# Expert outputs added onto the tokens' rows in memory by the indirect DMA, in place of stored halves that a later stage adds up

**Profiler page.** One profiled execution on the slowest core, in us unless ns is written; L12 is line 12 of the kernel. 1 busy time (PEld: TensorE's weight loads), 2 busy tenths in 40 slices (PEclk: granted clock), 3 DMA queues, 4 the chain that ended last, 5 costly groups with the idle time before them and its releaser, 6 DMA issues. The chain is left out here.

```text
span 860.2 us, 26975 instructions
## 1 busy us (share of the span) xinstructions
PE 713.1 (83%) x8818; PEld 579.4 (67%) x8819; DVE 517.2 (60%) x1827; ACT 480.2 (56%) x968; POOL 347.0 (40%) x406
## 2 busy tenths in 40 slices
PE   1589989931999999999788999986099999999960
PEld 1256666630888888888535777775078888888850
DVE  3499998952555555565256476676245555555534
ACT  0488766621666666666237687741066666666620
POOL 1564866565133333333431025567613333333330
PEclk9999999975999999999886799997599999999995
DMA  6135111112111111111152001111211111111117
GB/s 186 37 100 160 44 47 43 53 64 72 42 47 47 50 44 50 47 46 47 51 189 76 4 7 36 40 42 53 74 39 47 47 50 44 50 47 47 49 54 262
DMA packets 53547, 54.45 MB, mean 63 GB/s; under 512 B 8192, under 2 KB 43008, under 8 KB 53472
## 3 DMA queue, kind: packets, MB, share of 16 engines
q1 hardware_dynamic: 41024, 31.61, 13.2%
q0 software_dynamic: 8640, 18.11, 6.4%
q10 hardware_dynamic: 3808, 3.70, 1.3%
HBM read 29.51 MB, written 23.86 MB: 62 GB/s over the span
## 5 line engine op out<-in xcount | busy, mean ns | idle before, releaser
L1641 POOL DMA_INDIRECT expert_out<-moe_b_out,moe_b_place x71 | 68.1, 959 | 145.7 <-DVE moe_b_out L1797 145.7
L1641 POOL DMA_INDIRECT expert_out<-moe_a_out,moe_a_place x71 | 67.7, 954 | 145.4 <-DVE moe_a_out L1797 145.4
L1673 PE MATMUL wide<-wgu,moe_b_hi 128*128 x284 | 95.0, 415 | 0.0
L1673 PE MATMUL wide<-wgu,moe_a_hi 128*128 x284 | 94.3, 413 | 0.1
L1058 POOL DMA_INDIRECT routed<-stream,lb_place x64 | 62.1, 970 | 38.3 <-issue 15.4
L1689 PE MATMUL wide<-wd,moe_b_hidT 128*128 x568 | 75.4, 276 | 1.4 <-DVE moe_b_out L1797 0.7
L1689 PE MATMUL wide<-wd,moe_a_hidT 128*128 x568 | 75.3, 276 | 1.3 <-DVE moe_a_out L1797 0.7
L472 POOL DMA_INDIRECT routed<-stream,la_place x64 | 62.6, 978 | 27.7 <-issue 17.2
L1689 PEld LDWEIGHTS wide<-wd,moe_b_hidT 128*128 128x128 f32 x568 | 69.0, 192 | 2.3 <-issue 2.3
L1689 PEld LDWEIGHTS wide<-wd,moe_a_hidT 128*128 128x128 f32 x568 | 69.0, 192 | 2.0 <-issue 2.0
L1748 ACT ACTIVATE moe_b_glow<-wide 128x512 f32<-128x512 f32 x71 | 42.6, 600 | 44.3 <-PE wide L1673 44.3
(11 more groups left out here) (280 smaller groups left out, 1686.7 us busy)
## 6 DMA issues: line engine op xcount, KB each, us to landing
moe_a_rows<-routed SPq DMA_DIRECT2D x71, 67.0 KB
moe_b_rows<-routed SPq DMA_DIRECT2D x71, 67.0 KB
lb_outs<-expert_out SPq DMA_DIRECT2D x8, 512.0 KB
la_stage<-in_wg SPq DMA_DIRECT2D x8, 256.0 KB, 2.7
la_stage<-in_wu SPq DMA_DIRECT2D x8, 256.0 KB, 3.2
wd<-in_wd SPq DMA_DIRECT2D x8, 256.0 KB, 3.8
kept<-stream SPq DMA_DIRECT2D x8, 256.0 KB
lb_kept<-kept SPq DMA_DIRECT2D x8, 256.0 KB
```

The source lines that it names most:

```text
L1641: pool.indirect_dma_start(d.expert[:, :], bass.IndirectOffsetOnAxis(ap=place[s % 4][:, 0:1], axis=0), out[u][:, :], None).then_inc(stored[ ...
L1673: last = nc.tensor.matmul(ps[u][:, :], x[u][:, :], w(j, part), start=i == 0, stop=i == 2)
```

**Timings so far.**

| What | Value |
|---|---|
| device time, three runs | 864.16, 864.39, 855.99 us (median 864.16) |
| the profiled execution's own time | 862.0 us |
| its span in the profile | 860.2 us |
| TensorE matmuls, busy | 713.1 us, 83% |
| VectorE, ScalarE, GpSimd, busy | 517.2, 480.2, 347.0 us |
| mean granted TensorE clock | 0.924 of full speed |
| one expert scatter on GpSimd | 0.95 to 0.96 us, 71 in each expert stage |
| first to last expert scatter | 224.8 to 421.3 us, and 635.7 to 832.4 us |
| median issue to landing of an expert scatter | 2.2 us |
| DMA traffic | 54.45 MB, 63 GB/s over the span |

**Task.**

```python
x = x + attention_a(layernorm(x))          # blocks of 64 positions
x = x + ffn(layernorm(x))
x = x + attention_b(layernorm(x))          # across the 16 rows, toroidal bias
x = x + ffn(layernorm(x))

def ffn(x):
    logits = x @ Wr
    top_vals, top_idx = top_k(logits, 2)
    combine = sum(softmax(top_vals)[..., None] * one_hot(top_idx, 8))
    h = silu(x @ Wg[e]) * (x @ Wu[e])                   # for each expert e
    return sum_e combine[:, e] * (h @ Wd[e]) / sqrt(12)
```

**Patch.** The scatter of an expert stage adds its rows in memory: in stage (a) onto `kept`, in stage (b) onto the output tensor. Empty rows get a place beyond the tensor, which the bounds check skips. Two adds on the same row may not overlap. Within one expert's tiles no token appears twice, so a scatter waits for its predecessor only where the expert changes (and in steps 1 and 2), and otherwise for the one three steps earlier. The count to wait for is a third column of the step table, which GpSimd loads into a register in each step. The second attention layer reads `kept` alone and writes its own result to the output tensor as the base. The combining stage is gone.

```diff
@@ make_table
+    nc.vector.memset(k.table[:, :, 2], 1)
+    then(nc.vector.tensor_tensor(r.other, k.step_expert[0:1, 1:STEPS], k.step_expert[0:1, 0:STEPS - 1], ALU.not_equal))
+    nc.vector.scalar_tensor_tensor(k.table[:, 1:STEPS, 2], r.other, 16.0, k.const[0:1, C_AFTER + 1:C_END], ALU.mult, ALU.add)
...
@@ second_layer
-            def fetch_outs(c):
-                if c >= 2:
-                    sp.wait_ge(joined, c - 1)
-                sp.dma_start(outs[c % 2][:, :, :].rearrange("p t c -> p (t c)"), crossed(d.outputs, c, BATCH))\
-                    .then_inc(outs_loaded[c % 2], 16)
...
+            for c in range(QUADS):
+                sp.wait_ge(summed, c + 1)
+                for t in range(BATCH):
+                    sp.dma_start(crossed(d.out, c, BATCH)[:, :, t * D:(t + 1) * D], k.stream[:, c * BATCH + t, 0:D]).then_inc(based, 16)
...
-            def join(c):
-
-                dve.wait_ge(kept_loaded[c], 16)
-                dve.wait_ge(outs_loaded[c % 2], 16 * (c // 2 + 1))
-                tile = k.stream[:, c * BATCH:(c + 1) * BATCH, 0:D]
-                nc.vector.tensor_tensor(tile, kept[:, c, :, :], outs[c % 2][:, :, 0:D], ALU.add).then_inc(half_joined, 1)
-                dve.wait_ge(half_joined, c + 1)
-                nc.vector.tensor_tensor(tile, tile, outs[c % 2][:, :, D:2 * D], ALU.add).then_inc(joined, 1)
-
             def measure1(c):
                 u = c % 2
-                dve.wait_ge(joined, c + 1)
...
+                dve.wait_ge(loaded[c], 16)
...
@@ experts
+    total = (d.kept, d.out)[layer]
...
                 out_ready.wait(pool, n)
+                if 1 <= s < 3:
+                    pool.wait_ge(stored[1 - u], 16)
+                elif s >= 3:
+                    after = pool.value_load(k.table[0:1, bass.ds(n, 1), 2:3].rearrange("p a c -> p (a c)"),
+                                            min_val=16, max_val=16 * STEPS)
+                    pool.wait_ge(stored[1 - u], after)
                 settle(k, pool)
-                pool.indirect_dma_start(d.expert[:, :], bass.IndirectOffsetOnAxis(ap=place[s % 4][:, 0:1], axis=0),
-                                        out[u][:, :], None).then_inc(stored[u], 16)
+                pool.indirect_dma_start(total[:, :], bass.IndirectOffsetOnAxis(ap=place[s % 4][:, 0:1], axis=0),
+                                        out[u][:, :], None, bounds_check=TOKENS - 1, oob_is_err=False,
+                                        compute_op=ALU.add).then_inc(stored[u], 16)
...
-                nc.vector.scalar_tensor_tensor(place[v][:, :], rows[v][:, D + 1:D + 2], k.step_expert[:, bass.ds(n, 1)],
-                                               rows[v][:, D:D + 1], ALU.not_equal, ALU.add).then_inc(placed.sem, 1)
+                nc.vector.tensor_copy(place[v][:, :], rows[v][:, D:D + 1]).then_inc(placed.sem, 1)
...
@@ build
-        stages = [(setup,), (first_layer,), (experts, 0), (second_layer,), (experts, 1), (combine,)]
+        stages = [(setup,), (first_layer,), (experts, 0), (second_layer,), (experts, 1)]
```

More of the change, by code:

```diff
@@ L52 @@
 REGION_ROWS = EXPERTS * REGION + SPARE * P
-C_IDENT, C_UPPER, C_BIAS, C_EYE, C_EXPERT, C_BASE, C_STEP, C_ROOT, C_TOKEN, C_TAIL, C_HEAD, C_END = (int(x) for x in np.cumsum(
-    [0, P, P, 32, 32, EXPERTS, EXPERTS, STEPS, 1, TILES, EXPERTS + SPARE, 4]))
+C_IDENT, C_UPPER, C_BIAS, C_EYE, C_EXPERT, C_BASE, C_STEP, C_ROOT, C_TOKEN, C_OUT, C_TAIL, C_HEAD, C_AFTER, C_END = (int(x) for x in np.cumsum(
+    [0, P, P, 32, 32, EXPERTS, EXPERTS, STEPS, 1, TILES, TILES, EXPERTS + SPARE, 4, STEPS]))
 ROW = D + 6
@@ L75, in constants @@
     c[:, C_ROOT] = -0.5
-    c[:, C_TOKEN:C_TAIL] = 2 * (np.arange(TILES) * P + p[:, None])
-    c[:, C_TAIL:C_HEAD] = 2 * (TOKENS + np.arange(EXPERTS + SPARE) * P + p[:, None])
-    c[:, C_HEAD:C_END] = (p[:, None] % 32) // HD == np.arange(4)
+    c[:, C_TOKEN:C_OUT] = np.arange(TILES) * P + p[:, None]
+    c[:, C_OUT:C_TAIL] = p[:, None] % ROWS * POSITIONS + p[:, None] // ROWS * TILES + np.arange(TILES)
+    c[:, C_TAIL:C_HEAD] = TOKENS + np.arange(EXPERTS + SPARE) * P + p[:, None]
+    c[:, C_HEAD:C_AFTER] = (p[:, None] % 32) // HD == np.arange(4)
+    c[:, C_AFTER:C_END] = 16 * ((np.arange(STEPS) + 1) // 2 - 1)
     return c
@@ L159, in allocate @@
     k.step_expert = sb("step_expert", [P, STEPS])
-    k.table = sb("table", [1, STEPS + BEHIND, 2], I32)
+    k.table = sb("table", [1, STEPS + BEHIND, 3], I32)
     k.wqk = [sb("wqk_a", [P, 2, D]), sb("wqk_b", [P, 2, D])]
@@ L250, in _ @@
             nc.vector.tensor_copy(k.eye[:, :], k.const[:, C_EYE:C_EXPERT])
-            nc.vector.tensor_copy(k.stream[:, :, D], k.const[:, C_TOKEN:C_TAIL])
+            nc.vector.tensor_copy(k.stream[:, :, D], k.const[:, C_TOKEN:C_OUT])
             nc.vector.tensor_copy(k.tails[:, :, D], k.const[:, C_TAIL:C_TAIL + EXPERTS])
@@ L255, in _ @@
             nc.vector.tensor_copy(k.wqk[0][:, 1, :], raw[:, 1, :])
-            nc.vector.tensor_scalar(k.kbias[0][:, :], k.const[:, C_HEAD:C_END], cols[:, 1:2], None, ALU.mult)
+            nc.vector.tensor_scalar(k.kbias[0][:, :], k.const[:, C_HEAD:C_AFTER], cols[:, 1:2], None, ALU.mult)
             nc.vector.tensor_scalar(k.region[:, :], k.const[:, C_BASE:C_STEP], 1.0 / P, None, ALU.mult)
@@ L265, in _ @@
             nc.vector.tensor_copy(spread[:, :], bias[:, :].to_broadcast([P, P])).then_inc(bias_spread, 1)
-            nc.vector.tensor_scalar(k.kbias[1][:, :], k.const[:, C_HEAD:C_END], k.cols[:, 3:4], None, ALU.mult)
+            nc.vector.tensor_scalar(k.kbias[1][:, :], k.const[:, C_HEAD:C_AFTER], k.cols[:, 3:4], None, ALU.mult)
             nc.vector.tensor_scalar(k.wqk[1][:, 0, :], psF[:, 0:D], SCALE, None, ALU.mult)
@@ L389, in first_layer @@
         r.row_f, r.capped = side[:, 0:STEPS], side[0:1, TB // 2:TB // 2 + STEPS + 2 * BEHIND]
+        r.other = side[0:1, P:P + STEPS - 1]
         r.count_i, r.tiles_i = sb("count_i", [P, EXPERTS], I32), sb("tiles_i", [P, EXPERTS], I32)
@@ L946, in second_layer @@
         "inverted", "divided")
-    back, back_copied, mapped, summed, half_joined, joined, cleared, o_cleared = counted(
-        k, tag, "back", "back_copied", "mapped", "summed", "half_joined", "joined", "cleared", "o_cleared")
+    back, back_copied, mapped, summed, cleared, o_cleared, based = counted(
+        k, tag, "back", "back_copied", "mapped", "summed", "cleared", "o_cleared", "based")
     (stat2, moments2, rooted2, aggregated2, normed2, turned2, copied2, logits, taken, topped, indexed, hot_there, picked,
@@ L953, in second_layer @@
     sent, tails, totals, table_sem, gap_scaled = counted(k, tag, "sent", "tails", "totals", "table", "gap_scaled")
-    kept_loaded = counted(k, tag, *(f"kept{c}" for c in range(QUADS)))
-    outs_loaded = counted(k, tag, "outs0", "outs1")
+    loaded = counted(k, tag, *(f"loaded{c}" for c in range(QUADS)))
     psS = k.wide[0:2]
@@ L960, in second_layer @@
         two = lambda name, shape, dt=F32: [sb(f"{name}{u}", shape, dt) for u in range(2)]
-        outs = two("outs", [P, BATCH, TOPK * D])
         kept = sb("kept", [P, QUADS, BATCH, D])
@@ L1003, in _ @@
         def _(sp):
-            def fetch_outs(c):
-                if c >= 2:
-                    sp.wait_ge(joined, c - 1)
-                sp.dma_start(outs[c % 2][:, :, :].rearrange("p t c -> p (t c)"), crossed(d.outputs, c, BATCH))\
-                    .then_inc(outs_loaded[c % 2], 16)
-            for c in range(QUADS):
-                sp.dma_start(kept[:, c, :, :].rearrange("p t c -> p (t c)"), crossed(d.kept, c, BATCH))\
-                    .then_inc(kept_loaded[c], 16)
-                fetch_outs(c)
+            for c in range(QUADS):
+                sp.dma_start(kept[:, c, :, :].rearrange("p t c -> p (t c)"), crossed(d.kept, c, BATCH)).then_inc(loaded[c], 16)
+            for c in range(QUADS):
+                sp.wait_ge(summed, c + 1)
+                for t in range(BATCH):
+                    sp.dma_start(crossed(d.out, c, BATCH)[:, :, t * D:(t + 1) * D], k.stream[:, c * BATCH + t, 0:D]).then_inc(based, 16)
             sp.wait_ge(table_sem, 1)
@@ L1018, in _ @@
                 sp.dma_start(d.routed[bass.ds(end + e * REGION, P), :], k.tails[:, e, :]).then_inc(tails, 16)
+            sp.wait_ge(based, 16 * TILES)
             sp.wait_ge(tails, 16 * EXPERTS)
@@ L1300, in _ @@
             last.then_inc(cleared, 1)
+            nc.vector.tensor_copy(k.stream[:, :, D], k.const[:, C_OUT:C_TAIL])
             number = k.const[:, C_EXPERT:C_BASE]
-            def join(c):
-                dve.wait_ge(kept_loaded[c], 16)
-                dve.wait_ge(outs_loaded[c % 2], 16 * (c // 2 + 1))
-                tile = k.stream[:, c * BATCH:(c + 1) * BATCH, 0:D]
-                nc.vector.tensor_tensor(tile, kept[:, c, :, :], outs[c % 2][:, :, 0:D], ALU.add).then_inc(half_joined, 1)
-                dve.wait_ge(half_joined, c + 1)
-                nc.vector.tensor_tensor(tile, tile, outs[c % 2][:, :, D:2 * D], ALU.add).then_inc(joined, 1)
```

(12 more changed lines are left out.)

**Outcome.** The edit cost 5.2% of the run time.

The changed kernel took 906.17 us, the median of ten runs (901.08 to 909.72). The kernel before took 862.1 us, also the median of ten. One of those ten took 1095.16 us, a slow run that the ratio leaves out; the other nine lie between 855.99 and 864.48 us. The ratio is 1.052, with a 95% interval of 1.048 to 1.055.

The account below looks back on a forecast made before the run. It took the expert loop as bound by TensorE (period about 2.8 us), the last stage and second attention layer's start by memory round trips. 864 - 29 saved + 3 added = 838 us, range 824 to 872 us.

Parts of the forecast that it names:

- the added latency of a scatter: Expert loops: register load, second GpSimd wait and add in memory make each scatter 0.5 to 0.8 us longer, mostly hidden.
- this ring: Expert loop: output scaled at 700.1, scatter 701.2, landing seen 703.7, VectorE work about 1.4 us, output two steps later 705.8.
- The slack: Expert loop: about 0.7 us left free in every two steps, so most added scatter time stays hidden.
- strongest way to the other side: Expert loops: scatter 1.7 us longer, 142 steps grow 0.5 us each, 71 against 29 us, about 905 us; slower: 0.16.
- The removed last stage: Kernel end: without the combining stage the span ends when the last scatter lands, about 25 us less.
- The start of the second attention layer: Second attention layer: first statistics need only `kept`, 3 to 4 us less, plus 1 us for the remaining joins.
- The waits at expert changes: Expert stages: waits for a predecessor at about seven expert changes per stage cost a few tenths each, 2 us in all.
- The longer table: Each layer: the longer step table costs under 1 us per layer.

**Why the prediction was wrong.**

**The outcome.** The prediction was 838 us with a range of 824 to 872 us; the kernel takes 906 us, 5.2% more than before (1.048 to 1.055). The outcome it gave 16%, slower by over 1%, came true.

**The main cause.** The expert loops became latency bound. Around them runs a ring that spans two steps: a scatter lands, VectorE gets past its wait for that landing, multiplies, subtracts and scales the next output, and GpSimd issues the scatter of that output. VectorE's wait, which protects a small index tile, stands ahead of the product and the subtraction. They don't need the landing, yet they run behind it, and so does the output, which needs the same landing: it starts 1.06 us after VectorE got past the wait. The ring grew to 6.42 us per two steps, 3.21 per step, where TensorE, busy for 194.4 of the 196.7 us of a loop, had set a pace of 2.81. The first to last scatter of a stage took 196.7 us before and 232.2 after, and 196.5 and 231.6 in the other stage, 71 us more for both. With VectorE's wait moved behind its output, and the tile's row numbers kept in a spare column until then, the kernel took 845.36 us; the add, the register load and the order waits were all still there. That is 61 us less than the changed kernel. The granted TensorE clock was 1.00 of full speed over both loops before, and 1.00 and 0.99 after, so it is not the cause.

**The step that failed: the added latency of a scatter.** The prediction named this ring, estimated that 0.7 us of slack was left in it and that a scatter would take 0.5 to 0.8 us longer, and so hid the cost. The traces show 1.8 us longer, in two parts:

- From issue to the landing seen by VectorE 3.47 us instead of 2.43, 1.0 us more. With the add alone taken out, the issue fell from 1.55 to 0.98 us and the kernel took 837.14 us.
- From the end of the output to the issue 1.55 us instead of 0.79, 0.76 us more, nearly all of it for the register load that stands between the two. With that load moved ahead of the wait for the output, the way is 0.88 us, so the load is 0.67 us, and the kernel took 870.75 us. With the load done twice it is 2.09 us and the kernel took 939.93 us.

The two savings, 69 and 35 us, overlap and cannot be added: below 2.81 us per step TensorE sets the pace.

**The slack was roughly right.** Before the change the ring needs 2.43 + 1.06 + 0.35 + 0.79 = 4.63 us if VectorE's work between the wait and the output is taken at the 1.06 us of the kernel after, where the prediction had 1.4, and the two steps took 5.67. About 1.0 us was free, not 0.7. Of 1.8 us added, 0.8 us did not fit, 0.4 us per step. The mean step of a loop grew by more, 0.5 us (2.81 to 3.32), because the first step and the expert changes added to it. The prediction's strongest way to the other side had put 1.7 us of latency at 905 us. It had the right mechanism and nearly the right latency, but was given too little weight. That it lands 1 us from the measured 906 is in part luck: it came to 0.5 us per step from the ring alone, with too little slack, and left out the expert changes and the later start of the first loop.

**The removed last stage: right.** The forecast was 25 us, and the stretch from the last scatter to the end went from 27.8 to 3.4 us, 24.4 us less.

**The start of the second attention layer: right in place; the size of the gain is not settled.** The forecast was 4 to 5 us in all. The first statistics start 3.5 us sooner after the first read is issued (6.2 instead of 9.7 us), as forecast, and 3.0 us sooner after the last scatter. From the last scatter ahead of the layer to the first one behind it 2.3 us were gained (214.4 to 212.1 us, both at a mean granted clock of 0.83). The four kernels of the experiments have this layer as it is in the changed kernel, and their one trace each gives 203.9 to 208.4 us for the stretch, at granted clocks of 0.86 to 0.90. So this stretch varies between traces by more than the gain in question, and the 2.3 us don't show that the forecast was too high.

**The waits at expert changes: present, but larger than forecast.** The prediction had 2 us for both stages. The changed kernel's loop (b) takes 232.2 us, against 70 x 3.24 = 227 us at the rate of a stretch without changes (58.3 us for 18 steps): about 5 us in this stage beyond the steady rate. The first step, in which the scatter also waits for its predecessor, took 5.68 us, 2.4 us over that rate. Behind it four expert changes of each stage show as a second long gap between issues in a row, 3.9 to 4.2 us each, about 0.8 us over the rate, so some 3 us per stage and 6 in all. Beside the 71 us of the loops that is small. These waits are needed because two adds on one row may not overlap: the Trainium skill, "DMA: Bandwidth & Descriptors", section "Rules for kernel authors", says that a write which lands between an accumulating DMA's read and its write is lost, and tells one to wait for the earlier DMA's semaphore. No run here left such a wait out, so the traces show only its price.

**What stays open.** The first attention layer, whose work was hardly touched, ran 4.3 us longer up to its table, and the first scatter of (a) came 5.5 us later. The longer table accounts for 0.14 us of it (5.67 instead of 5.53 us). The granted clock was 0.96 instead of 1.00 between 60 and 100 us and 0.94 instead of 1.00 between 150 and 180 us; what lowered it was not looked into. In one trace each of the four kernels of the experiments, whose first layer is that of the changed kernel, the first scatter came at 227.7 to 234.3 us, so this stretch varies by as much between traces. How the step splits between the add's longer issue and its longer way in memory was not separated either.

**What to carry to other kernels.**

Before a loop's DMA gets an add, a load or a wait, write down the ring that runs through its completion: issue to landing, every instruction that stands in order behind the wait for the landing, and the way back to the next issue, divided by the number of buffers in steps. What the sum lacks to the loop's period is all that can be added for nothing. Here the ring needed 4.63 us of the 5.67 that two steps took, and of 1.8 us more latency 0.8 were paid in every two steps, though TensorE no longer set the pace. A wait for a landing belongs behind the work that doesn't need it, and a register load ahead of the wait it serves: here these two moves of a few lines each were worth 61 and 35 us, each made alone; both together were not run.

**What the runs showed of the hardware that was not expected.**

- An indirect scatter of 128 rows of 512 bytes kept GpSimd for 1.55 us with an add and 0.98 us with the same bounds check but no add. The queue's packets went from 8640 to 24544, which over 142 expert scatters is 112 more for each; bytes stayed at 17.2 MB. Its landing moved from 2.2 to 3.3 us after the issue.
- A register load on GpSimd from a table in on-chip memory, with its register operations and the check of its bounds, took 0.67 us of the way from a ready output to the issue (1.55 us with it there, 0.88 with it moved ahead), and a second one 0.54 us. The load instruction itself shows as 0.29 us:

```profile
L1635 POOLq FUSED_REGOPS  x264: 61/150/181, 240.9 to 905.1; - x132
L1635 POOLq TENSOR_LOAD <-table x136: 283/292/497, 240.4 to 904.8; - x136
L1635 POOLq SEQ_ASSERT  x136: 18/18/28, 241.1 to 905.3; - x136
```

- The Trainium skill, "DMA: Bandwidth & Descriptors", section "Latency and other measured facts", gives about 600 ns as the floor of such a load. The row above is half of that, and the whole sequence, at 0.67 us, is somewhat more; the measurement decides, and for a ring the 0.67 us is what counts.
- The profile's attribution can mislead where two events nearly coincide. It puts many of GpSimd's waits down to a landing DMA. In the kernel with the load moved ahead the long gaps between issues were mostly 3.5 to 3.9 us, shorter than the 4.0 us or so that a wait for the direct predecessor takes at an expert change, so most of those scatters can't have been waiting for it; what is left in the program is the wait for their output.
